# Token norms by batch-norm statistics, with mean and rstd applied in one operation per token tile

### Which function is being tuned?

```python
def layer_norm(v, w, b):
    m = v.mean(-1, keepdims=True)
    var = v.var(-1, keepdims=True)
    return (v - m) * lax.rsqrt(var + EPS) * w + b
...
y = layer_norm(x, norm1_w, norm1_b)          # focal block, before its projections
...
m = layer_norm(x1, norm2_w, norm2_b)         # focal block, before its MLP
m = gelu(m @ fc1_w + fc1_b) @ fc2_w + fc2_b
return x1 + m
```

### What does the change do?

The four operations over the whole tile group become operations per token tile: `bn_stats` and `bn_aggr` give mean and variance of each token, and one `tensor_scalar` per tile subtracts the mean and multiplies by rstd. ScalarE's `square` and its buffer are gone. The wait for a free `cen` buffer moves from `center` to `scale`, and GpSimd's bias additions to `x` now wait until the scaling has read `x`.

```diff
-    def center(self, dve, m, x, turned):
+    def center(self, dve, m, x):
 
         u = m.buf(2)
-        self.nc.vector.tensor_reduce(self.sum[:, u], x, AX.X, ALU.add).then_inc(self.summed, 1)
-        m.wait_freed(dve, turned, 2)
-        dve.wait_ge(self.summed, m.made())
-        self.nc.vector.scalar_tensor_tensor(self.cen[:, u], self.sum[:, u].unsqueeze(2).broadcast_to([P, self.tiles, C]), -1.0 / C,
-                                            x, ALU.mult, ALU.add).then_inc(self.centered, 1)
-
-    def square(self, act, m):
-        act.wait_ge(self.centered, m.made())
-        self.nc.scalar.activation(self.sq[:, m.buf(2)], self.cen[:, m.buf(2)], ACT.Square).then_inc(self.squared, 1)
-
-    def variance(self, dve, m):
-        u = m.buf(2)
-        dve.wait_ge(self.squared, m.made())
-        self.nc.vector.tensor_reduce(self.ssq[:, u], self.sq[:, u], AX.X, ALU.add).then_inc(self.ssqd, 1)
-        dve.wait_ge(self.ssqd, m.made())
-        self.nc.vector.tensor_scalar(self.var[:, u], self.ssq[:, u], 1.0 / C, self.eps, ALU.mult, ALU.add).then_inc(self.vard, 1)
+        for j in range(self.tiles):
+            last = self.nc.vector.bn_stats(self.part[:, u, j], x[:, j])
+        last.then_inc(self.gathered, 1)
+        dve.wait_ge(self.gathered, m.made())
+        for j in range(self.tiles):
+            last = self.nc.vector.bn_aggr(self.moments[:, u, j], self.part[:, u, j])
+        last.then_inc(self.centered, 1)
+        dve.wait_ge(self.centered, m.made())
+        self.nc.vector.tensor_scalar(self.var[:, u], self.moments[:, u, :, 1], self.eps, None, ALU.add).then_inc(self.vard, 1)
...
-    def scale(self, dve, m):
+    def scale(self, dve, m, x, turned):
 
         u = m.buf(2)
         dve.wait_ge(self.rstdd, m.made())
-        self.nc.vector.tensor_tensor(self.cen[:, u], self.cen[:, u], self.rstd[:, u].unsqueeze(2).broadcast_to([P, self.tiles, C]),
-                                     ALU.mult).then_inc(self.normed, 1)
+        m.wait_freed(dve, turned, 2)
+        for j in range(self.tiles):
+            last = self.nc.vector.tensor_scalar(self.cen[:, u, j], x[:, j], self.moments[:, u, j, 0:1], self.rstd[:, u, j:j + 1],
+                                                ALU.subtract, ALU.mult)
+        last.then_inc(self.normed, 1)
...
                             norm.rsqrt(pool, m)
+                            pool.wait_ge(norm.normed, m.made())
                             nc.gpsimd.tensor_tensor(tokens_of(m), tokens_of(m), b[:, :].unsqueeze(1).broadcast_to([P, TILES, C]), ALU.add).then_inc(biased, 1)
...
                     if t == TURN_AT:
-                        pool.wait_ge(norm2.centered, m.made())
+                        pool.wait_ge(norm2.normed, m.made())
                         nc.gpsimd.tensor_tensor(x[:, m.n], x[:, m.n], wide(m2_b), ALU.add).then_inc(x1_biased, 1)
```

More of the change, by code:

```diff
@@ L122, in __init__ @@
         self.nc, self.eps, self.minus_half, self.tiles = nc, eps, minus_half, tiles
[L123 to L129, removed]
@@ L130, in __init__ @@
-        self.summed, self.centered, self.squared, self.ssqd, self.vard, self.rstdd, self.normed = (ph.sem(f"{name}_{n}") for n in names)
-    def center(self, dve, m, x, turned):
-        u = m.buf(2)
-        self.nc.vector.tensor_reduce(self.sum[:, u], x, AX.X, ALU.add).then_inc(self.summed, 1)
-        m.wait_freed(dve, turned, 2)
-        dve.wait_ge(self.summed, m.made())
-        self.nc.vector.scalar_tensor_tensor(self.cen[:, u], self.sum[:, u].unsqueeze(2).broadcast_to([P, self.tiles, C]), -1.0 / C,
-                                            x, ALU.mult, ALU.add).then_inc(self.centered, 1)
@@ L141, in square @@
-    def square(self, act, m):
-        act.wait_ge(self.centered, m.made())
-        self.nc.scalar.activation(self.sq[:, m.buf(2)], self.cen[:, m.buf(2)], ACT.Square).then_inc(self.squared, 1)
-    def variance(self, dve, m):
-        u = m.buf(2)
-        dve.wait_ge(self.squared, m.made())
-        self.nc.vector.tensor_reduce(self.ssq[:, u], self.sq[:, u], AX.X, ALU.add).then_inc(self.ssqd, 1)
-        dve.wait_ge(self.ssqd, m.made())
-        self.nc.vector.tensor_scalar(self.var[:, u], self.ssq[:, u], 1.0 / C, self.eps, ALU.mult, ALU.add).then_inc(self.vard, 1)
+        self.part = ph.sb(f"{name}_part", [P, 2, tiles, 6])
@@ new lines, in __init__ @@
+        self.moments = ph.sb(f"{name}_moments", [P, 2, tiles, 2])
+        self.var, self.rstd = (ph.sb(f"{name}_{n}", [P, 2, tiles]) for n in ("var", "rstd"))
+        self.cen = room.take([P, 2, tiles, C]) if room else ph.sb(f"{name}_cen", [P, 2, tiles, C])
+        self.gathered, self.centered, self.vard, self.rstdd, self.normed = (ph.sem(f"{name}_{n}") for n in ("gathered", "centered", "vard", "rstdd", "normed"))
+    def center(self, dve, m, x):
+        u = m.buf(2)
+        for j in range(self.tiles):
[7 more added lines that the diff above has]
+        self.nc.vector.tensor_scalar(self.var[:, u], self.moments[:, u, :, 1], self.eps, None, ALU.add).then_inc(self.vard, 1)
@@ L324, in step @@
                         dve.wait_ge(x_loaded[m.n], 16)
-                        ln.center(dve, m, x[:, m.n], turned)
-                        ln.variance(dve, m)
-                        ln.scale(dve, m)
+                        ln.center(dve, m, x[:, m.n])
+                        ln.scale(dve, m, x[:, m.n], turned)
                     for m in at(2):
@@ L357, in step @@
                 def step(at):
-                    for m in at(0):
-                        ln.square(act, m)
                     for m in at(1):
@@ L681, in step @@
                     for m in at(C_):
-                        gate_norm.scale(dve, m)
+                        gate_norm.scale(dve, m, tokens_of(m), y_turned)
                     for m in at(A):
@@ L685, in step @@
                         dve.wait_ge(x1_done, m.made())
-                        mlp_norm.center(dve, m, tokens_of(m), m_turned)
-                        mlp_norm.variance(dve, m)
+                        mlp_norm.center(dve, m, tokens_of(m))
                     for m in at(D):
@@ L691, in step @@
                     for m in at(A):
-                        mlp_norm.scale(dve, m)
+                        mlp_norm.scale(dve, m, tokens_of(m), m_turned)
                     for m in at(B_):
@@ L696, in step @@
                         dve.wait_ge(x2_done, m.made())
-                        gate_norm.center(dve, m, tokens_of(m), y_turned)
+                        gate_norm.center(dve, m, tokens_of(m))
                     for m in at(C_):
                         gate(m, 0, slice(0, P))
-                    for m in at(B_):
-                        gate_norm.variance(dve, m)
                     for m in at(C_):
@@ L741, in step @@
                         gelu(m, 1)
-                    for m in at(A):
-                        mlp_norm.square(act, m)
                     for m in at(B_):
@@ L755, in step @@
                         gate_gelu(m, 1)
-                    for m in at(B_):
-                        gate_norm.square(act, m)
                 act.wait_ge(pads, 2)
@@ L1833, in step @@
                 for m in at(4):
-                    if t == PROJECT_AT + 1:
-                        norm2.square(act, m)
                     if t == TURN_AT:
@@ L1848, in step @@
                         aT_out(m, t - 2)
[L1849 to L1853, removed]
         step(first, range(SCAN_SCALE))
@@ L1916, in step @@
                         dve.wait_ge(x1_done, m.made())
-                        norm2.center(dve, m, x[:, m.n], out_turned)
-                    if t == PROJECT_AT + 1:
-                        norm2.variance(dve, m)
+                        norm2.center(dve, m, x[:, m.n])
                     if t == PROJECT_AT + 2:
-                        norm2.scale(dve, m)
+                        norm2.scale(dve, m, x[:, m.n], out_turned)
                 for m in at(3):
@@ L1927, in step @@
                         dve.wait_ge(scan.evacuated, scan.left(m.n))
-                        scan_norm.center(dve, m, x[:, m.n], weighted)
-                    if t == SCAN_VARIANCE:
-                        scan_norm.variance(dve, m)
+                        scan_norm.center(dve, m, x[:, m.n])
                     if t == SCAN_SCALE:
-                        scan_norm.scale(dve, m)
+                        scan_norm.scale(dve, m, x[:, m.n], weighted)
                     if t == CENTER:
                         dve.wait_ge(x_ready, m.made())
-                        norm1.center(dve, m, x[:, m.n], in_turned)
-                    if t == VARIANCE:
-                        norm1.variance(dve, m)
+                        norm1.center(dve, m, x[:, m.n])
                     if t == SCALE:
-                        norm1.scale(dve, m)
+                        norm1.scale(dve, m, x[:, m.n], in_turned)
             for m in at(4):
```

### What does the profiler show before the change?

How to read it: one execution, slowest core, us unless ns; L and a number is a source line. 1 busy time by engine, 2 the same in 40 slices (tenths; PEclk the granted TensorE clock), 3 DMA queues, 4 the chain that set the end, 5 groups by cost and what they waited for, 6 DMA issues and landing times.

```text
span 808.9 us, 10609 instructions; the slowest of 8 cores (798.0 to 808.9 us)
## 1 busy us (share of the span) xinstructions
PE 654.6 (81%) x4314; PEld 345.5 (43%) x4314; DVE 549.3 (68%) x586; ACT 332.9 (41%) x486; POOL 315.3 (39%) x172
## 2 busy tenths in 40 slices
PE   0967459998836899989769979999769988998885
PEld 0556336664636443323322332233322345655564
DVE  3349836531394188899997999889999836557422
ACT  2139104321281477546346655335334232245331
POOL 4025022210000065678765676766766421121000
PEclk9975569985958899999989989999999997559969
DMA  7620160000203030001000000000001000000000
GB/s 179 181 49 5 53 172 1 0 1 0 64 2 79 0 103 0 0 1 67 11 1 1 0 1 0 1 0 1 0 0 26 0 1 1 2 1 11 11 1 19
DMA packets 18914, 21.19 MB, mean 26 GB/s; under 512 B 14841, under 2 KB 16082, under 8 KB 17938
## 3 DMA queue, kind: packets, MB, share of 16 engines
q1 hardware_dynamic: 18866, 20.52, 9.6%
HBM read 16.55 MB, written 3.96 MB: 25 GB/s over the span
## 4 chain that ended last, share of the span: by engine, by line
PE 38%; DVE 13%; issue 12%; ACT 3%; POOL 0%; POOLq 0%; DVEq 0%; ACTq 0%
PE s_banks L1235 12%; DVE s_banks L1419 6%; PE s_banks L1199 6%; PE s_banks L1217 4%; PE s_banks L1194 3%; DVE s_state L1425 3%; PE s_banks L1706 2%; PE s_banks L1190 2%; PE s_banks L204 1%; PE s_banks L1727 1%; PE s_banks L1733 1%; PE s_banks L1677 1%; PE s_banks L1667 1%; ACT s_c_rep L1325 1%; PE s_banks L1700 1%
## 5 line engine op out<-in xcount | busy, mean ns | idle before, releaser
L1479 POOL TENSOR_TENSOR s_state<-s_state,s_c_rep 128x1024 f32<-128x1024 f32 x95 | 226.0, 2382 | 113.2 <-DVE s_state L1425 112.0
L1425 DVE TENSOR_TENSOR_SCAN s_state<-s_decay,s_banks 128x1024 f32<-128x1024 f32 x96 | 219.5, 2287 | 3.6 <-ACT s_decay L1325 0.3
L1235 PE MATMUL s_banks<-s_state,ident 128*128 128x512 f32 x384 | 189.7, 622 | 0.0
L1325 ACT ACTIVATE s_decay<-s_dt,s_a_neg 128x1024 f32<-128x1024 f32 x96 | 109.3, 1146 | 100.0 <-DVE s_state L1425 99.8
L1419 DVE TENSOR_TENSOR s_banks<-s_dx,s_banks 128x1024 f32<-128x1024 f32 x96 | 116.5, 1213 | 27.7 <-PE s_banks L1194 21.1
L1235 PEld LDWEIGHTS s_banks<-s_state,ident 128*128 128x128 f32 x384 | 73.3, 197 | 111.4 <-issue 90.2
L1194 PE MATMUL s_banks<-s_rows,s_sel 96*128 96x512 bf16 x232 | 67.1, 389 | 36.4 <-DVE s_state L1425 36.4
L1194 PEld LDWEIGHTS s_banks<-s_rows,s_sel 96*128 96x128 bf16 x232 | 20.3, 99 | 100.8 <-DVE s_state L1425 63.4
L155 POOL TENSOR_TENSOR w_w_n_stats<-w_w_n_stats,minus_half 128x4 f32<-128x4 f32 x12 | 12.2, 1014 | 115.0 <-DVE w_w_n_stats L150 115.0
L1325 ACT ACTIVATE s_c_rep<-s_banks 128x512 f32<-128x512 f32 x64 | 35.1, 591 | 17.7 <-PE s_banks L1194 12.9
L426 DVE COPY b_lev<-b_gel 32x512 f32<-32x512 f32 x51 | 30.4, 597 | 9.4 <-ACT b_gel L483 8.6
(11 more groups left out here) (227 smaller groups left out, 953.8 us busy)
## 6 DMA issues: line engine op xcount, KB each, us to landing
tw_chunk<-in_tw SPq DMA_DIRECT2D x5, 1152.0 KB, 15.8
tw_chunk<-in_tw SPq DMA_DIRECT2D x2, 1536.0 KB, 25.2
scratch_parts<-s_part SPq DMA_DIRECT2D x2, 768.0 KB, 3.5
s_rows<-scratch_parts SPq DMA_DIRECT2D x8, 192.0 KB
x<-in_x SPq DMA_DIRECT2D x2, 384.0 KB, 3.5
scratch_mix<-b_acc SPq DMA_DIRECT2D x3, 256.0 KB, 2.9
mix_sum<-scratch_mix SPq DMA_DIRECT2D x3, 256.0 KB, 4.6
scan_y<-in_pick SPq DMA_DIRECT2D x1, 768.0 KB, 6.0
```

The costliest lines, as they stand in the source:

```text
L1235: last = nc.tensor.matmul(ysum[:, half(h)], k.ident[:, :], state[:, t % RING, half(h)], start=(n == 0), stop=(n == NS - 1))
L1325: return nc.scalar.activation(dst, src, *a, **kw)
L1425: nc.vector.tensor_tensor_scan(state[:, t % RING, :], decay[:, t % DECAYS, :], inputs[t % 2][:, :], 0.0, ALU.mult, ALU.add).then_inc(scann ...
L1479: nc.gpsimd.tensor_tensor(state[:, t % RING, :], state[:, t % RING, :], c_rep[:, n, :], ALU.mult).then_inc(weighted, 1)
```

### How long did it take before?

| | before |
|---|---|
| median of 3 runs | 817.03 us (809.43 to 829.47) |
| profiled execution | 810.67 us |
| its span (slowest core; 798.0 to 808.9 over the cores) | 808.9 us |
| busy share: TensorE (PE), VectorE (DVE), ScalarE (ACT), GpSimd (POOL) | 81%, 68%, 41%, 39% |
| granted TensorE clock, per core | 0.863 to 0.878 |

### What was expected?

The prediction saw no single engine as the limit, but a chain through TensorE, VectorE, ScalarE and GpSimd containing each norm. Gains of 7, 2, 3, 1.7 and 1 us made 15, less 2 for TensorE waits: 817 less 13, 804 us, range 794 to 814.

### What happened to the run time?

The kernel now needs 3.1% less time.

The changed kernel takes 786.45 us (median of 6 runs, 782.51 to 797.09) against 810.89 us (median of 6, 809.43 to 829.47): ratio 0.969, 95% interval 0.966 to 0.972. The ratio leaves out the longest run of each kernel, in which the chip was in a slower state. The forecast range began at 794 us. Its profiled execution took 787.67 us, with core spans of 776.6 to 785.9 us.

The account below looks back on a forecast made before the run.

Parts of the forecast that it names:

- The starting point: Time of the whole kernel before the change, taken as 817 us, from which the forecast subtracted 13.
- The length of a norm: Last norm of the kernel: 5.03 us before, about 3.3 us (2.4 to 4.1) after, 1.7 us less.
- The twelve small operations of a norm: Operations added per norm: 0.10 to 0.26 us each on 96 elements, at most 0.17 us for an aggregation.
- The collision with the bias addition: GpSimd's bias add beside the last norm's scaling: 1.34 us against 0.55 for the reduction; the change removes it.
- The term of the window stage: Window stage: 1.7 us gained from the last norm, 1 us from the other norms, hidden behind softmax work.
- no single engine is the limit where the change acts: Mixing and window stages: a chain from TensorE to VectorE, ScalarE, GpSimd and back, with each token norm in it.
- The term of the mixing stage: Mixing stage: 7 us from four norms before the MLP, 2 us from four before the gate, partly hidden.
- The focal projection: Start of the kernel: its two norms of 768 elements were to gain 3 us.
- The 2 us taken off: Whole sum: of 15 us gained, about 2 us were expected to come back as waits for TensorE.
- The strongest way to the other side: Window stage: 0.5 us more VectorE work per norm, and the moved bias add colliding with softmax operations; about 822 us.

### Why was the prediction wrong?

**Main cause.** The change made the kernel 24 us faster, not 13, because it shortened TensorE's waits for norms in the window stage, and TensorE's granted clock then stayed at the full level (2.4 GHz, against 1.2 at the half level) for longer. In that stage the time at half the clock fell from 62.7 to 28.6 us and the stage from 134.6 to 117.2 us (means of the cores); the same 1082 operations kept TensorE busy for 99.7 instead of 113.6 us. With one more GpSimd power of 1 us in the chain of each window norm of the changed kernel, the time at half rose to 49.0 us and the stage to 127.6. With the old norms kept and TensorE's waits merely filled with products of the identity, the time at half fell to 8.2 us, the stage to 120.3 us and the kernel from 812.9 to 797.5 us. With the clock held in this way before and after, the norms were worth only 5.2 us of the 17.4; some 12 us are the clock's.

**The starting point** was 817.03 us, the median of three runs; six runs have 810.89. Of the 17.5 us between the forecast of 804 and the measured 786.45, 6.1 come from there and 11.4 from the gain.

**The length of a norm** was forecast as 3.3 us (2.4 to 4.1) against 5.03. It measured 3.53, 1.50 us less against a forecast of 1.7. The twelve small operations of a norm were put at 0.10 to 0.26 us each; in rows of four the aggregations cost 0.10 us each, the statistics 0.19 and the scalings 0.26. A scaling by itself takes 0.32 us, above that bound, but four in a row overlap.

**The collision with the bias addition** was read rightly as a cause: GpSimd's addition ran beside VectorE's scaling and lengthened it. With the addition moved alone, the scalings of the mixing stage went from 1250 to 555 ns and the kernel from 813.1 to 803.4 us. Its worth was misplaced: the forecast looked for it in the mixing stage, which gained 2.3 us in that run, while the window stage gained 7.8.

**The term of the window stage** failed: 1.7 us for the last norm and 1 us for "the other window norms, hidden behind softmax work". It measured 17.4 us. They were not hidden: even with the clock held, shorter norms are worth 5.2 us in that stage. In the kernel before, TensorE waited six times for a scaling there, 11.5 us on a typical core. And a wait was priced by its own length, while in this stage the clock fell after such waits. On seven of eight cores of the kernel before, it fell to the half level after a wait of 1.7 us for the norm of the second item, and the stretch from the stage's first key to its first residual addition took 35.3 to 36.8 us; on the eighth it did not fall there, and the stretch took 28.7. The page of the profile before showed it: its row of granted clock reads 7, 5, 5, 9, 9, 6 and 9 tenths in the last seven slices, while TensorE was busy for 8 or 9 tenths in all but the last. The prediction used that row nowhere, and it began from the premise that no single engine is the limit where the change acts; TensorE was busy for 84% of the window stage and 88% of the mixing stage.

**The term of the mixing stage** failed the other way: 9 us forecast, 2.9 measured. Four norms were counted in full (7 us) and four in part (2 us), with no look at which of them TensorE waits for. On core 7, TensorE waited for a norm's scaling once in the whole stage, 4.7 us before and 3.5 after; a wait of 1.7 us for VectorE's modulation product shrank to 0.6. The stage's products take the same time as ever: TensorE was busy for 81.5 of 92.6 us before and 81.8 of 89.8 after, with 33 us at half the clock in both. The addition moved alone brought the stage to 90.3 us, so most of the 2.9 us are the collision's.

**The focal projection**, with two norms of 768 elements, gained 2.1 us against 3.

**The 2 us taken off** the sum, as other engines would then wait for TensorE, had the wrong sign in the window stage, where TensorE itself was done 14 us sooner, and was too small in the mixing stage, where TensorE's busy time stayed as it was and 6 of the 9 us did not come. **The strongest way to the other side**, 822 us by more VectorE work, did not come: VectorE's busy time in the window stage fell from 70.2 to 67.8 us. With the bias addition moved alone and the old norms kept it was 67.7, so it fell because the collisions went.

The Trainium skill, "TensorE: Matmul & The Clock Gate", Part 1, says that the default state is throttled and that activity releases it. The run with the old norms and filled waits agrees: work without use took the time at half from 62.7 to 8.2 us. The Trainium skill, in the section Terms of "TensorE: Matmul & The Clock Gate", puts the penalty at the throttled time multiplied by the share of clock pulses held back, which is half of it at the half level. Here the cores of the kernel before differ by less, 0.29 us per us (47.0 us at half with a stage of 130.5, 74.9 with 138.6). A likely reason, not tested, is that TensorE is not the limit at every moment.

What decides whether a wait of a given length leads to a fall stays open: the same wait of 1.7 us did so on seven cores of the kernel before and not on the eighth, and on six cores and not on two once the bias addition was moved. In the changed kernel with its waits filled two cores had no time at half the clock and two others 16.5 us.

### What carries over to other kernels?

Where TensorE is the busiest engine and its granted clock lies under the full level, look at the stretch at half clock that follows a wait before you price its removal by its length: here 6 us less of waits for norms made 17 us. Count only norms for which TensorE waits, by the view of waits, stage by stage; a stage with a busy TensorE gains little from the other norms, as the mixing stage did with 2.9 us. And a clock that falls can be held without rewriting the chain: 66 products of the identity in the waits of the old kernel brought 15 us where the change brought 24. Size such a fill by the measured length of a product: with 100 products in the six waits for norms, some of them past the end of the wait, the clock was held as well, but the stage took 128.8 us instead of 120.3.

### What did the runs show of the hardware?

- The same instructions can take 7 to 8 us longer on one core than on another of the same execution, where the difference seen is the clock: from the first key to the first residual addition of the window stage of the kernel before, 28.7 us on the core that stayed at the full level, 35.3 to 36.8 on the seven others.
- A `tensor_scalar` with mean and rstd as operands per partition takes 325 ns on 96 elements, longer than `bn_stats` on the same 96 (247 ns) or an aggregation (157 ns). In a row of four the cost is 1.05, 0.74 and 0.38 us.
- GpSimd's addition of SBUF data beside a VectorE operation with two SBUF inputs makes the latter take 1.34 to 1.39 us instead of 0.55. The Trainium skill, "SBUF — State Buffer" (SBUF: two separate sides), describes it: the port pair that the two share is an exclusive lock, and the loser blocks. The trace agrees that one is held up: the scalings of the mixing stage took 1250 ns, and 555 once the addition was moved.
- A 128x128 float product of the identity costs 0.24 us in a row at the full clock (3.39 us for 14) and 0.47 at half (4.21 us for nine, at a granted clock of 0.50).
